# First feed-forward written out over both batches, with half of the second layer's norm, projections and first rows inside it

## What was changed

In the first feed-forward the second batch's first four chunks alternate with the first batch's four down projections, so the hidden units have a buffer per batch. When the first batch is done, its half of the second layer's norm, its turns and the projections of tiles 0 to 3 go in among the second batch's later chunks, through banks 6 and 7, and their rotations and the stacking of tiles 0 and 1 follow among the second batch's down projections and updates. The other half follows the last update in a new order. The silu behind the down projection becomes a sigmoid on ScalarE and one more multiplication on VectorE. The loops around the other layers stay as they were.

```diff
-        he0 = r1b[:, 2048:2048 + 11 * 512].rearrange("p (m t) -> p m t", m=11)
-        hs0 = R1[:, 4096:5120].rearrange("p (m t) -> p m t", m=2)
+        he0 = [R1[:, o:o + 2816].bitcast(BF16).rearrange("p (m t) -> p m t", m=11) for o in (1024, 3840)]
+        hs0 = [R1[:, o:o + 1024].rearrange("p (m t) -> p m t", m=2) for o in (6656, 13824)]
-        sc0 = [R1[:, 6144 + 512 * i:6656 + 512 * i] for i in range(3)]
+        sc0 = [R1[:, 9216 + 512 * i:9728 + 512 * i] for i in range(3)]
+        fpost0, gpost0 = ([R2[:, o + 256 * i:o + 256 * i + 256] for i in range(2)] for o in (2048, 2560))
...
+        TURN1 = {7: (0, 1)}
+        FIRST1 = {9: (0, 1), 10: (2, 3)}
...
@@ GpSimd
+            for n in range(NCH):
+                weigh_gate(0, n)
-            for m in range(TPB):
-                rotate_sin(m)
+            for n in range(TPB):
+                weigh_gate(1, n)
+            ln_rstd(1, (0,))
+            for n in range(TPB, NCH):
+                weigh_gate(1, n)
+                if n == 9:
+                    rotate_sin(0)
+                    rotate_sin(1)
+            rotate_sin(2)
+            rotate_sin(3)
-            for m in range(NT):
+            stack1_middle(0)
+            ln_rstd(1, (1,))
+            stack1_middle(1)
+            stack1_middle(2)
+            rotate_sin(4)
+            rotate_sin(5)
+            stack1_middle(3)
+            rms(1)
+            rotate_sin(6)
+            stack1_middle(4)
+            rotate_sin(7)
+            for m in range(5, NT):
-                if m == 2:
-                    rms(1)
-                if m + TPB < NT:
-                    rotate_sin(m + TPB)
...
@@ TensorE
+                    bank = PS[6 + k % 2 if l == 1 else k]
-                            ins = tr(PS[k][:, (m * DC + c) * P:(m * DC + c + 1) * P],
+                            ins = tr(bank[:, (m * DC + c) * P:(m * DC + c + 1) * P],
             def stack1_transpose(m):
 
-                if m < 2:
-                    pe.wait_ge(v_stored, NT + 3 * (m + 1))
-                else:
+                if m >= 2:
...
+            def project1(m):
+
+                if m == 0:
+                    pe.wait_ge(ld["attn1"], 64)
+                if m % TPB < 2:
+                    pe.wait_ge(xnt_ready, LN_PAIRS + 2 * (m // TPB) + 2)
-                    pe.wait_ge(xnt_ready, 2 * LN_PAIRS)
-                    for m in range(NT):
-                        for c in range(DC):
-                            ins = mm(PS[m][:, 0:NP1], XNT[:, c, m * P:(m + 1) * P], wqkv1[:, c, :],
-                                     start=c == 0, stop=c == DC - 1)
-                        ins.then_inc(qkv_ps, 1)
-                    for m in range(NT):
-                        stack1_transpose(m)
+                    pe.wait_ge(v_stored, NT + m - 1)
+                for c in range(DC):
+                    ins = mm(PS[6 + m % 2][:, 0:NP1], XNT[:, c, m * P:(m + 1) * P], wqkv1[:, c, :],
+                             start=c == 0, stop=c == DC - 1)
+                ins.then_inc(qkv_ps, 1)
...
+                def down(tile):
+                    b, t = tile // TPB, tile % TPB
+                    if b == 1 and t < 2:
+                        pe.wait_ge(v_stored, NT + 3 + t)
+                    elif tile >= 2:
+                        pe.wait_ge(f["f"], tile - 1)
...
+                for n in range(NCH):
+                    gate_up(0, n)
+                for t in range(TPB):
+                    down(t)
+                    gate_up(1, t)
+                for n in range(TPB, NCH):
+                    gate_up(1, n)
+                    ln_transpose(1, TURN1.get(n, ()))
+                    for m in FIRST1.get(n, ()):
+                        project1(m)
+                for t in range(TPB):
+                    down(TPB + t)
+                stack1_transpose(0)
+                ln_transpose(1, (2, 3))
+                stack1_transpose(1)
+                project1(4)
+                project1(5)
+                stack1_transpose(2)
+                project1(6)
+                project1(7)
+                for m in range(3, NT):
+                    stack1_transpose(m)
...
@@ ScalarE
+                def gate(b, n):
+                    idx, r = b * NCH + n, (HID0 + SH0)[ORDER0[n]][1]
+                    act.wait_ge(f["gu_ps"], idx + 1)
+                    fn(act0[idx % 3][0:r, :], PS[idx % 3][0:r, :], ACT.Sigmoid).then_inc(f["act"], 1)
+
+                def post(tile):
+                    act.wait_ge(f["f"], tile + 1)
+                    if tile >= 2:
+                        act.wait_ge(f["xup"], tile - 1)
+                    fn(gpost0[tile % 2], fpost0[tile % 2], ACT.Sigmoid).then_inc(f["g"], 1)
+
+                for n in range(NCH):
+                    gate(0, n)
+                for t in range(TPB):
+                    post(t)
+                    gate(1, t)
+                for n in range(TPB, NCH):
+                    gate(1, n)
+                    ln_copy(1, TURN1.get(n, ()))
+                    for m in FIRST1.get(n, ()):
+                        take(m)
+                post(4)
+                post(5)
+                stack1_first(0)
+                post(6)
+                post(7)
+                stack1_first(1)
+                ln_copy(1, (2, 3))
+                stack1_first(2)
+                stack1_copy(0)
+                take(4)
+                take(5)
+                stack1_copy(1)
+                stack1_first(3)
+                take(6)
+                take(7)
+                for m in range(2, NT):
+                    stack1_copy(m)
+                    if m + 2 < NT:
+                        stack1_first(m + 2)
...
@@ VectorE
+                    g = gpost0[tile % 2]
-                    own(tt(gpost[tile % 2], gpost[tile % 2], S[:, tile, :], ALU.mult))
-                    tt(X[:, tile, :], X[:, tile, :], gpost[tile % 2], ALU.add).then_inc(f["xup"], 1)
+                    own(tt(g, g, fpost0[tile % 2], ALU.mult))
+                    own(tt(g, g, S[:, tile, :], ALU.mult))
+                    tt(X[:, tile, :], X[:, tile, :], g, ALU.add).then_inc(f["xup"], 1)
+
+                def tail(tile):
+                    dve.wait_ge(f["y_ps"], tile + 1)
+                    tt(fpost0[tile % 2], PS[6 + tile % 2][:, 0:D], XN[:, tile, :], ALU.add).then_inc(f["f"], 1)
...
+                for n in range(NCH):
+                    hidden(0, n)
+                for t in range(TPB):
+                    tail(t)
+                    if t >= 1:
+                        update(t - 1)
+                    hidden(1, t)
+                update(TPB - 1)
+                dve.wait_ge(f["xup"], TPB)
+                ln_stats(1, 0)
+                hidden(1, 4)
+                hidden(1, 5)
+                ln_scale(1, 0)
+                for n in range(6, 11):
+                    hidden(1, n)
+                rotate(0)
+                rotate(1)
+                hidden(1, 11)
+                hidden(1, 12)
+                rotate(2)
+                rotate(3)
+                tail(4)
+                for tile in range(5, NT):
+                    tail(tile)
+                    update(tile - 1)
+                    if tile == 6:
+                        stack1_rest(0)
+                update(NT - 1)
+                ln_stats(1, 1)
+                stack1_last(0)
+                stack1_rest(1)
+                ln_scale(1, 1)
+                stack1_last(1)
+                for m in range(2, NT):
+                    stack1_rest(m)
+                    stack1_copies(m - 2)
+                    if m + 2 < NT:
+                        rotate(m + 2)
+                    if m == 5:
+                        router(1)
+                    stack1_last(m)
+                stack1_copies(NT - 2)
+                stack1_copies(NT - 1)
...
```

More of the change, by code:

```diff
@@ L475, in _, with ln_rstd @@
             pool.wait_ge(const_made, 1)
-            def ln_rstd(l):
-                for b in range(B):
+            def ln_rstd(l, halves=range(B)):
+                for b in halves:
                     r = rstd[:, TPB * b:TPB * (b + 1)]
@@ L568, in _, with weigh_gate @@
                 pool.wait_ge(comb_in[i], 16 * (FIRST_SEGMENTS if i == 0 else len(SEGMENTS) - FIRST_SEGMENTS))
[L569 to L577, removed]
+            def weigh_gate(b, n):
+                if ON_POOL[n]:
+                    idx, m = b * NCH + n, ORDER0[n]
+                    pool.wait_ge(f["act"], idx + 1)
+                    pool.tensor_tensor(sc0[idx % 3], act0[idx % 3], combB[m][:, b * SEQ:(b + 1) * SEQ], ALU.mult)\
+                        .then_inc(f["prod"], 1)
+            for n in range(NCH):
+                weigh_gate(0, n)
             pool.wait_ge(ot_sb, 2)
@@ new lines, in project0 @@
+            def project0():
+                pe.wait_ge(ld["attn0"], 32)
+                for m in range(NT):
+                    if m >= 2:
+                        pe.wait_ge(res1, m - 1)
+                    for c in range(DC):
```

(172 more changed lines are left out.)

22 lines of the change are left out of this document (1 added, 21 removed).

## What the kernel has to compute

```python
g = flat @ shared_gate.T; u = flat @ shared_up.T
shared_out = jax.nn.sigmoid(g) * u @ shared_down.T
he = jax.nn.sigmoid(ge) * ue                    # every expert, weighted by comb
return x + shared_out + routed                  # first feed-forward
...
x = (x - mean) / sqrt(var + eps)                # second layer's norm
q = rms_norm(x @ q_kernel); k = rms_norm(x @ k_kernel); v = x @ v_kernel
# then rotary embedding of q and k, 16 query heads and 4 key heads of 16 features
```

## Where the time went without the edit

| what | us |
|---|---|
| median of three runs (lowest, highest) | 1375.63 (1374.1, 1376.28) |
| the profiled execution's own time | 1388.66 |
| its span | 1386.9 |
| TensorE busy in the span | 1242.7 (90%) |
| VectorE busy | 732.5 (53%) |
| ScalarE busy | 613.1 (44%) |
| GpSimd busy | 123.7 (9%) |

### Its profile

One profiled execution on the slowest core, in us unless ns is written; L12 is line 12 of the kernel. 1 busy time (PEld: TensorE's weight loads), 2 busy tenths in 40 slices (PEclk: granted clock), 3 DMA queues, 4 the chain that ended last, 5 costly groups with the idle time before them and its releaser, 6 DMA issues.

```text
span 1386.9 us, 18855 instructions
## 1 busy us (share of the span) xinstructions
PE 1242.7 (90%) x6390; PEld 777.9 (56%) x6396; DVE 732.5 (53%) x2019; ACT 613.1 (44%) x1518; POOL 123.7 (9%) x144
## 2 busy tenths in 40 slices
PE   4988888768999878999999899899999999999994
PEld 3644444442257554656565587666666666667853
DVE  4867615574134268888888640344443444446357
ACT  1734443367852214555555502344444544442053
POOL 3140012263100400000000000000000000000000
PEclk9979999869899989999999999999999999999998
DMA  8000100401112600000000001110000000000000
GB/s 214 26 16 30 44 27 0 137 33 46 46 46 73 228 0 16 13 12 12 12 9 11 1 1 72 38 39 24 20 16 23 12 24 12 24 12 1 1 0 30
DMA packets 27661, 48.64 MB, mean 35 GB/s; under 512 B 3998, under 2 KB 22398, under 8 KB 26246
## 3 DMA queue, kind: packets, MB, share of 16 engines
q1 hardware_dynamic: 25318, 38.13, 8.6%
q0 software_dynamic: 2256, 9.37, 2.3%
HBM read 40.36 MB, written 9.19 MB: 36 GB/s over the span
## 4 chain that ended last, share of the span: by engine, by line
PE 67%; DVE 13%; issue 11%; ACT 5%; POOL 3%; DMA 1%; SPq 0%; ACTq 0%; POOLq 0%; DVEq 0%
PE bank L887 12%; PE bank L903 8%; PE bank L894 8%; PE bank L880 5%; PE bank L872 5%; PE bank L898 4%; PE bank L776 3%; PE bank L760 3%; PE bank L1107 2%; PE bank L1069 2%; ACT PT L1346 2%; PE bank L1202 2%; PE bank L1125 1%; PE bank L1188 1%; PE bank L731 1%
## 5 line engine op out<-in xcount | busy, mean ns | idle before, releaser
L1232 ACT COPY R<-bank 128x512 f32<-128x512 f32 (+4 forms) x203 | 110.5, 560 | 324.3 <-PE bank L903 142.8
L1867 DVE CUSTOM_DVE_ANT_0 bank<-bank,mask_row 128x128 f32<-128x128 f32 (+3 forms) x256 | 127.0, 497 | 173.4 <-PE bank L894 170.9
L887 PE MATMUL bank<-XNT,W 128*128 128x512 f32 x416 | 200.1, 605 | 6.9 <-ACT R L1232 3.8
L1371 ACT ACTIVATE R<-bank,nm 128x128 f32<-128x128 f32 (+3 forms) x256 | 136.2, 532 | 109.0 <-DVE nm L1867 108.0
L894 PE MATMUL bank<-R 128*128 128x512 f32 (+3 forms) x384 | 134.3, 434 | 0.0
L1346 ACT ACTIVATE PT<-bank 128x512 f32<-128x512 f32 (+3 forms) x256 | 110.7, 520 | 51.1 <-PE bank L765 38.3
L887 PEld LDWEIGHTS bank<-XNT,W 128*128 128x128 f32 x416 | 75.2, 191 | 100.8 <-issue 92.8
L872 PE MATMUL bank<-W,R 128*128 128x256 f32 x576 | 125.3, 380 | 3.2 <-ACT R L1232 3.2
L872 PEld LDWEIGHTS bank<-W,R 128*128 128x128 f32 x576 | 109.1, 190 | 18.7 <-ACT R L1232 2.1
L898 PE MATMUL bank<-identf,R 128*128 128x128 f32 x640 | 112.3, 275 | 7.1 <-DVE R L1884 5.5
L903 PE MATMUL bank<-PT,R 128*128 128x128 f32 (+3 forms) x384 | 112.0, 435 | 5.6 <-ACT PT L1232 4.2
(11 more groups left out here) (257 smaller groups left out, 1782.4 us busy)
## 6 DMA issues: line engine op xcount, KB each, us to landing
W<-in_wq SPq DMA_DIRECT2D x32, 128.0 KB, 2.0
W<-in_wo SPq DMA_DIRECT2D x2, 2048.0 KB, 8.9
W<-in_egu SPq DMA_DIRECT2D x1, 2816.0 KB
W<-in_wk SPq DMA_DIRECT2D x20, 128.0 KB, 2.1
W<-in_wv SPq DMA_DIRECT2D x20, 128.0 KB, 2.1
R<-xg SPq DMA_DIRECT2D x5, 512.0 KB, 4.6
yg<-R SPq DMA_DIRECT2D x5, 512.0 KB, 3.1
W<-in_wa SPq DMA_DIRECT2D x2, 1024.0 KB, 4.8
```

The costliest lines, as they stand in the source:

```text
L887: ins = mm(bank[:, :], wqkv23[:, s, c, :], XNT[:, c, b * SEQ:(b + 1) * SEQ], start=c == 0, stop=c == DC - 1)
L1232: return nc.scalar.copy(dst, src)
L1371: return fn(Pr[c][:, 0:n], PS[c][:, 0:n], ACT.Exp, scale=-1.0, bias=nm[:, c:c + 1], accum_out=esum[:, c:c + 1])
L1867: return dve.tensor_tensor_reduce(out=s[:, 0:n], in0=s[:, 0:n], in1=mask_row[:, SEQ - n:SEQ], scale=-1.0, scalar=-MASKED, op0=ALU.add, op1 ...
```

## Forecast, written ahead of the run

It took the kernel as bound by TensorE in the feed-forward, then by a 52.8 us chain of waits through all engines. The sum -2.24 - 1.79 + 0.4 + 2 = -1.6 us gave 1374.0 us, range 1368.5 to 1379.5.

## Measured

New time over old: 0.9962, so close to no change.

| what | before | after |
|---|---|---|
| median of six runs, us (lowest, highest) | 1375.43 (1374.1, 1379.01) | 1370.63 (1368.99, 1371.7) |
| the profiled execution's own time, us | 1388.66 | 1369.79 |
| its span, us | 1386.9 | 1368.0 |

The ratio is 0.9962 with a 95% interval of 0.995 to 0.9975: 4.8 us faster. A second set of twelve runs beside nineteen of before gave 1370.15 to 1374.58 us, ratio 0.9973 (0.9959 to 0.9986), 4.4 us.

What follows compares the result with a forecast made beforehand.

Steps and rivals of the forecast that it cites:

- the chain behind the last update: From the last update at 262.74 to the second attention at 315.51: a chain of waits of 52.8 us through all engines.
- that the chain behind the last update hardly shortens beyond the 8.2 us of turns and projections and 1.8 us of statistics: Behind the last update: tiles 4 to 7 still pass every step in sequence; before, attention came 19.0 us after their root mean squares.
- the work that leaves the chain lengthens the feed-forward: In the feed-forward: TensorE is full there, so 8.2 us of moved turns and projections make the last update 8.2 us later.
- New waits in the feed-forward, estimated at 2 us: In the feed-forward: VectorE does norm and rotations in order ahead of chunks and down projections TensorE waits for, adding 2 us.
- The idle time at the seam of the batches, 2.24 us: At the second batch's start: TensorE's idle 2.24 us goes, covered by the first batch's down projections, with no table change.
- the added multiplication: In the last update: one more multiplication, 0.4 us by the neighbouring row of its size.
- that the table for the silu was part of that idle time: At the second batch's start: no table change for the silu is one of two reasons the 2.24 us of idle time goes.
- The way to a slower time, 6 us more of stalls than estimated: In-order waits of VectorE and ScalarE stall TensorE 6 us more than estimated, giving 1380 us; slower had chance 0.27.

## Looking back

### Why the prediction was right in its range and too small in its gain

Forecast was 1374.0 us, 1.6 us less than the 1375.6 us of the three runs known then and no change that counts, in a range of 1368.5 to 1379.5 us. Measured were 1370.63 us, 4.8 us faster than before (second set: 4.4). The outline was right: work leaves the chain behind the last update and lengthens the feed-forward. But two terms of the sum were too small, one on each side, and that they nearly cancel is luck.

**Main cause of the gain.** Two parts of the change, each of which gains about 3 us by itself. With the half of the second layer's start pulled forward and no alternation the kernel took 1371.5 us, with the alternation and nothing pulled forward 1371.3, where before took 1374.3 in the same set; the sigmoid alone took 1374.0. What the pulled work does is plain in every trace: from the last update of X to the second attention's first score the four traces of kernels without it took 50.5 to 52.8 us (both of before 52.8), the four with it 39.1 to 39.8 (both of after 39.5). Between before and after that is 13.3 us less. What it costs depends on TensorE's clock: the feed-forward took 74.1 us in both traces of after, 64.0 in the first of before and 61.2 in the second, in which the clock did not fall. So the whole stretch gained 3.1 us by one trace of before and 0.4 by the other, and the size of the gain rests on the medians.

**The two parts together give less than their sum of 5.8 us.** The intervals alone do not show this. But take the executions, few as they are, whose mean granted clock was 0.971 or more of full speed: nine of before took 1371.1 to 1372.4 us, three with the alternation alone 1367.5 to 1369.2, two with the pulled work alone 1367.9 and 1368.1, and four of the whole change 1367.6 to 1369.0. There the whole gains no more than either part. The traces show why: with the alternation TensorE is done with the second batch's eighth chunk 42.8 us after the first matmul of the feed-forward, without it after 45.2, but VectorE ends the first half's scaling at 46.6 and 48.2 us. TensorE comes sooner and waits longer for the norm, 5.12 us instead of 2.36.

**The step that failed: that the chain behind the last update hardly shortens beyond the 8.2 us of turns and projections and 1.8 us of statistics.** That term was sized at 10.0 us and measured 13.3. The prediction counted TensorE's work and one VectorE operation; the half that moved took with it work of every engine in that chain. Behind the last update VectorE was busy 35.3 us before and 24.3 after, ScalarE 31.0 and 22.3, GpSimd 26.5 and 16.8. TensorE's own busy time there fell by 9.8 us, and 3.4 us of its waits went besides. The second half's root mean squares came 33.75 us behind the update before and 22.1 us after, and from there to the attention it took 17.4 us, where the prediction left the 19.0 us of before as they were. How the rest divides among the engines is not shown.

**Right: the work that leaves the chain lengthens the feed-forward, because TensorE is nearly full there.** 8.2 - 2.24 + 0.4 + 2 = 8.4 us was counted; it grew by 10.2 or 12.9 us, by which trace of before is taken.

**New waits in the feed-forward, estimated at 2 us: too little, for the reason given.** VectorE works in order, and the first half's statistics and scaling stood ahead of hidden units that TensorE needed. The waits of 1.90, 3.22 and 0.54 us are 5.7 us together. Behind the wait of 3.22 us TensorE's granted clock was 0.53 to 0.66, and the turn and the next two chunks took 1.92 and 2.79 us, where the kernel without the alternation took 1.30 and 1.89 at full clock. With the norm two to three chunks later, and the rotations behind the hidden units, the waits at the norm fell from 5.1 to 1.8 us and the kernel took 1366.4 us, against 1370.2 us for the change as it stands in the same rounds.

**The idle time at the seam of the batches, 2.24 us: right that it goes.** The alternation alone shortened the feed-forward by 1.8 us between two traces at full clock (61.2 to 59.4), which is 2.24 less the added multiplication. The median gained 3.0 us, with an interval of 0.8 to 5.4. What the prediction left out is that TensorE's clock can fall behind that wait, which cost 1.6 us in one trace of before and nothing in the other.

**Right, but without a gain of its own: that the table for the silu was part of that idle time.** Before, the load of 1.28 us stood ahead of the sigmoids that GpSimd, and behind it VectorE and TensorE, waited for. With the sigmoid and one more multiplication alone the load was gone and the time stayed where it was (1374.0 to 1374.3 us, ratio 0.9998, 0.9981 to 1.0014). GpSimd then ran beside VectorE's last update of the first batch, whose two multiplications took 1.38 and 1.26 us instead of 0.42, and the wait at the seam rose to 2.83 us.

**The way to a slower time, 6 us more of stalls than estimated:** the stalls came, 3.7 us more, with some 1.5 us of slow clock behind them. The 3.3 us that the chain shortened beyond its term made up for most of it.

**What stays open.** The medians gained 4.4 to 4.8 us, the stretch 0.4 to 3.1. The second attention took 71.3 us in the second trace of before and 70.6 in both of after, which is 0.7 us more; the rest was not located. Parts of the program that the change leaves alone differ by as much: from the third layer's feed-forward to the end the two traces of before took 533.1 and 531.0 us, both of after 531.4. How often TensorE's clock falls at the seam in an ordinary run was not counted.

### What to carry to other kernels

Behind a stage whose end is a chain through all engines, price what is pulled forward by the length of the chain that it leaves, not by the busiest engine's work. When work of the next stage goes into a full stage, look at what stands in front of it in the in-order engines: here, with statistics, scaling and rotations later, 3.4 us of TensorE's waits went. When an operation is taken off one engine, ask what starts sooner and beside what: here, without the table load, GpSimd started sooner, beside two VectorE multiplications that then took three times as long. Two improvements that free time at the same place need a run of each alone: here each gained about 3 us, and together 4.4 to 4.8.

### What the runs showed of the hardware

The same kernel with the same wait met a different clock. At the seam of the batches TensorE stood idle for 2.24 us in both traces of the kernel before. Behind it, in the first trace (the column before the last two is the granted clock as a share of 2.4 GHz):

```profile
234.60:236.50 1.90, 1.89 (x5) 0.91 (x6) 1.49 (x3) 0.00 (x0) 0.34 (x1) 0.50 0.00 0
236.30:240.70 4.40, 4.40 (x10) 1.52 (x9) 1.37 (x2) 0.60 (x1) 1.15 (x1) 0.82 0.00 0
```

and in the second:

```profile
232.10:233.20 1.10, 1.04 (x4) 0.31 (x4) 0.71 (x2) 0.00 (x0) 0.36 (x1) 1.00 0.00 0
233.20:236.80 3.60, 3.56 (x9) 1.33 (x10) 1.96 (x3) 0.60 (x1) 1.16 (x1) 1.00 0.00 0
```

In the first trace the engine fell to its lower level, 1.2 GHz, and the same two chunks took 1.6 us longer; in the second it stayed at 2.4 GHz. The Trainium skill says on its page "TensorE: Matmul & The Clock Gate", under "What's actually happening", that the number of slow matmuls at a kernel's start varies between runs of one kernel; these two traces show the same behind a wait in the middle of one.

VectorE's scaling of four tiles took 1.35 us before, with only small GpSimd operations beside it, and 2.98 us in the same form after, while GpSimd weighed two chunks:

```profile
266.22 1.35 DVE L1605 TENSOR_SCALAR XN<-X,mv,rstd 128x256 f32<-128x256 f32 x4
```

```profile
241.30 2.30 POOL L577 TENSOR_TENSOR R<-R,W 128x512 f32<-128x512 f32 x2
```

With the norm later, GpSimd weighed one chunk beside it (1.16 us), and it took 2.24 us. The Trainium skill's page "SBUF — State Buffer", under "Who interferes with whom", lists tensor_scalar among the VectorE operations that can contend with GpSimd for a port pair; the three durations fit that, and the ports themselves no trace shows. A multiplication of 128x256 on VectorE, which took 0.42 us with GpSimd idle, took 1.38 and 1.26 us beside a GpSimd multiplication in the kernel with the sigmoid alone.

In the first trace of before ScalarE stood idle for 4.76 us inside the second attention, with TensorE waiting for it; the second trace of the same kernel has no such wait:

```profile
342.74 1.08 ACT L1346 ACTIVATE PT<-bank 128x512 f32<-128x512 f32 x2 [4.76 <-remote]
```

What held ScalarE there is not known.
